# A new order of all steps, with short runs of identity transposes on TensorE, in a two-layer attention, expert and quantised-FFN kernel

## The chip, the cores and the metric

The kernel runs on one core of a Trainium2 chip. The metric is the device time in microseconds (us) of one execution. The kernel uses the five engines of the core: TensorE (PE in the profile, its weight loads PEld), VectorE (DVE), ScalarE (ACT), GpSimd (POOL) and SyncE (SP, which issues most DMAs).

## The reference

Inputs are x (4 x 256 tokens of 256 features, float32) and a memory ctx (4 x 1601 rows of 256 features) with a mask over its rows; the mask applies to the first layer alone. Cut to what matters:

```python
x = x + att1(layernorm(x))      # scores x·ctx / 16, masked, softmax over 1601 rows, times ctx
x = x + moe(layernorm(x))       # 8 experts, 2 per token: (silu(x Wg) * (x Wu)) Wd, 256 -> 256 -> 256, weighted
x = x + att3(layernorm(x))      # Q = x Wq^T; scores coef·(Q·ctx); thr = 54th largest score of the row;
                                # softmax over scores >= thr, times ctx, times Wo^T
x = x + ffn4(layernorm(x))      # h = gelu(bitlinear(x, w1)); bitlinear(h, w2), 256 -> 1024 -> 256
# bitlinear: per token, activations scaled by 127/max|.|, rounded and scaled back; weights rounded to -1, 0, 1
```

## The kernel before

**Tiles.** The 1,024 tokens are 8 tiles `t` of 128, two per batch. The 1,601 memory rows are four chunks `c` of about 400 columns for scores (`KCHUNKS`), and four units `u` of at most 4 x 128 rows for transposes and products (the last one ends with a block of 65 rows). The experts' tokens are sorted into tiles of 128 rows of one expert: group 0 holds the tokens of tiles 0 to 3, group 1 those of tiles 4 to 7, with 15 expert tiles `j` each.

**One order for all engines.** The whole program is the list `STEPS`, read from the string `ORDER`, written out by hand. A step has a name, a layer, group or tile, and a part, as `pvm.1.6.0`: the layer-1 product of tile 6, unit 0. Every engine walks the same list and issues the steps that are its own; so the list sets the order of each engine's queue, of SyncE's DMA queue too. Across engines a step waits on semaphores, whose counts are worked out from the list (`n(...)`): TensorE's product waits for ScalarE's copy of the transposes, and so on. Buffers come in rings, in the order in which the list uses them: two PSUM banks `T` for transposes, two `S` for scores, two `GU` for gate and up products, one `O` (down products, projections, router), one `A` (attention products); rings of three for gate/up weights (`wg_ring`), down weights (`wd_ring`), expert tokens (`xg`) and expert results (`y_sb`), four for gathered results (`yg`). A step that takes a place in a ring waits until the ring's earlier user is done.

**Steps by part.**

- Start and layer 1: `ldx`, `ldk`, `ldv` load token rows, chunks of the transposed memory, units of the memory (SyncE). `stats`, `aggr`, `var`, `rstd`, `norm` make the layernorm, `xT` transposes tokens (TensorE) and `xTe` copies them out. `s1` is one chunk of scores, `s1e` its eviction with the mask, `max1`/`exp1` the softmax, `pT`/`pTe` the transposes of one unit and their copy, `pvm` the unit's product, `r1`/`x1` the residual.
- Experts (layer 2): `router`, `rt1`, `rank`, `pos` choose experts and positions; `scat` writes token rows to their places in DRAM (GpSimd, indirect); `wg` and `wd` load an expert's weights and `xgl` its tokens (SyncE); `xgT`/`xgTe` transpose them, `GU` makes gate and up, `silu` and `mul` (with `upc` in group 1, where `mul` is on GpSimd) the hidden values, `down` the result, `ye` evicts it, `yst` stores it; `gat` gathers a token's result (GpSimd, indirect), `upd` adds it to the token.
- Layer 3: `qT`/`qTe` project the queries, `s3`/`s3e` make scores and evict them into one row of 1,601 (`row`). On VectorE `pairH` and `pairL` fold the row into the larger and the smaller of pairs (two rows of 801); seven rounds of `maxH` (eight largest) with `repH` (taken out) between, and four of `maxL` with `repL`, find candidates, `merge` and `thr` the 54th largest. `exp3` is the exponential, `cut` keeps what lies over the threshold, then `pT`, `pTe`, `pvm`, `aTe`, `wo`, `x3`.
- Last layer: `sq4`, `va4`, `rs4`, `cent` (centring), `xabs`, `xmx`, `xinv`, `xscl`, `xdeq`, `xmul`, `q4` (quantised activations), `q4e` (transposed copy), `up.t.h` and `gelu.t.h` (two halves of 512), `gabs`, `gmx`, `ginv`, `gdeq`, `gmul`, `h4T`/`h4e`, `dn`, `fin`, `store`. `cent`, `xmul` and `gmul` run on VectorE for the tiles of `TAIL` (6 and 7) and on ScalarE for the others; both engines raise the same semaphores, `cent_done`, `xmul_done`, `gmul_done`, and a step that uses the result waits for the count of all such steps ahead of it in the list.

**Places the diff touches.** `wg` on SyncE reads the number of the tile's expert from SBUF into a register (`value_load`, in the branch at L537); `wd` of the same tile, the next weight step in the list, uses that register. `warm.0` is one run of `WARM` = 10 identity transposes into the first `GU` bank.

## Time and profile before

| what | value |
|---|---|
| time, three runs | median 409.37 us (408.64 to 410.01) |
| profiled execution | 410.86 us, span of the profile 409.1 us |
| TensorE's granted clock, mean over the span | 0.958 of full |
| TensorE matmuls busy | 356.7 us (87%), 2124 instructions |
| TensorE weight loads busy | 284.2 us (69%) |
| VectorE busy | 286.0 us (70%), 698 instructions |
| ScalarE busy | 188.4 us (46%), 355 instructions |
| GpSimd busy | 70.7 us (17%), 151 instructions |
| DMA | 76.41 MB |

The span is the time from the first to the last instruction that the profile shows; the execution's own time is a little longer. Shares are of the span. Matmuls are pipelined, and an instruction's duration overlaps with its neighbours'.

### The profile page before, as it was taken

What the parts mean: (1) busy time and instruction counts of PE and PEld (TensorE: products, weight loads), DVE (VectorE), ACT (ScalarE), POOL (GpSimd) and SP (SyncE); (2) the same over time, 40 slices, a digit from 0 to 9 for tenths busy, and PEclk for the clock granted to TensorE, in tenths of its full rate; (3) what the DMA queues carried; (4) which work ended last, traced back from release to release, by engine and by line L of the source; (5) the groups of instructions that cost most, each with busy time, mean ns of one, the idle gap of its engine ahead of it and who ended that gap; (6) DMA issues with size and microseconds to landing.
All of it is one profiled execution on the core that took longest, in us unless ns stands there. A gap on an engine that the chain in (4) does not pass through costs nothing.

```text
span 409.1 us, 6797 instructions
## 1 busy us (share of the span) xinstructions
PE 356.7 (87%) x2124; PEld 284.2 (69%) x2124; DVE 286.0 (70%) x698; ACT 188.4 (46%) x355; POOL 70.7 (17%) x151
## 2 busy tenths in 40 slices
...
GB/s 234 282 223 102 244 351 305 290 295 188 291 316 279 261 182 108 97 232 215 271 275 242 329 287 241 211 144 10 171 106 195 6 39 34 16 249 0 73 26 53
DMA packets 70811, 76.41 MB, mean 187 GB/s; under 512 B 5356, under 2 KB 69496, under 8 KB 70776
## 3 DMA queue, kind: packets, MB, share of 16 engines
...
q14 instruction: 17, 0.14, 0.1%
...
## 4 chain that ended last, share of the span: by engine, by line
PE 46%; DVE 25%; DMA 9%; issue 9%; SPq 5%; POOL 3%; ACT 2%; ACTq 0%; POOLq 0%; DVEq 0%
PE S L943 12%; PE A L970 9%; PE GU L1026 9%; DVE cand_h L1309 4%; PE O L1036 4%; DVE fold L1321 4%; PE T L957 3%; DVE cand_l L1316 3%; PE A L974 3%; DMA xg<-xs 3%; DMA wg_ring<-Wu 2%; DMA yg<-ys,idx_u 2%; DVE fold L1326 2%; SPq L543 2%; DVE row L1345 2%
## 5 line engine op out<-in xcount | busy, mean ns | idle before, releaser
L1026 PEld LDWEIGHTS GU<-xgT,wg_ring 128*128 128x128 f32 x480 | 56.7, 192 | 6.6 <-issue 5.0
L1026 PE MATMUL GU<-xgT,wg_ring 128*128 128x128 f32 x480 | 59.1, 277 | 2.4 <-DMA wg_ring<-Wu 1.5
L693 ACT ACTIVATE pT<-T 128x512 f32<-128x512 f32 (+1 forms) x64 | 32.4, 513 | 49.7 <-PE T L957 44.1
L974 PEld LDWEIGHTS A<-pT,v_sb 128*128 128x128 f32 (+1 forms) x416 | 51.0, 198 | 5.3 <-issue 2.6
L974 PE MATMUL A<-pT,v_sb 128*128 128x128 f32 (+1 forms) x416 | 52.8, 282 | 2.0 <-DMA v_sb<-ctx 1.3
L1309 DVE MAX8 cand_h<-fold 128x8 f32<-128x801 f32 x56 | 54.4, 981 | 0.1
L943 PE MATMUL S<-k_sb,qT 128*128 128x400 f32 (+2 forms) x128 | 49.5, 526 | 4.0 <-ACT row L769 1.7
L943 PE MATMUL S<-k_sb,xT 128*128 128x400 f32 (+2 forms) x128 | 48.7, 518 | 0.8 <-ACT xT L678 0.8
L970 PE MATMUL A<-v_sb,pT 128*128 128x256 f32 (+1 forms) x208 | 48.6, 380 | 0.2 <-ACT pT L693 0.2
L1321 DVE MATCH_REPLACE8 fold<-cand_h,fold 128x801 f32<-128x801 f32 x48 | 46.8, 977 | 0.0
L957 PE MATMUL T<-ident,row 128*128 128x128 f32 (+1 forms) x208 | 34.0, 285 | 12.9 <-ACT pT L693 7.6
L1155 DVE CUSTOM_DVE_ANT_0 row<-S,mask_add 128x400 f32<-128x400 f32 (+2 forms) x32 | 18.0, 570 | 36.3 <-PE S L943 24.1
L970 PEld LDWEIGHTS A<-v_sb,pT 128*128 128x128 f32 (+1 forms) x208 | 38.2, 190 | 6.5 <-issue 0.9
L957 PEld LDWEIGHTS T<-ident,row 128*128 128x128 f32 (+1 forms) x208 | 26.3, 147 | 18.7 <-ACT pT L693 8.5
L943 PEld LDWEIGHTS S<-k_sb,qT 128*128 128x128 f32 x128 | 24.1, 200 | 20.3 <-issue 3.4
L943 PEld LDWEIGHTS S<-k_sb,xT 128*128 128x128 f32 x128 | 24.1, 197 | 15.4 <-issue 1.9
L1036 PE MATMUL O<-wd_ring,hid 128*128 128x256 f32 x120 | 31.3, 383 | 0.8 <-ACT y_sb L721 0.5
L1316 DVE MAX8 cand_l<-fold 128x8 f32<-128x801 f32 x32 | 31.5, 983 | 0.0
L592 POOL TENSOR_TENSOR rstd<-var_eps,minus_half 128x2 f32<-128x2 f32 (+1 forms) x16 | 10.2, 639 | 104.2 <-DVE var_eps L1129 104.2
L707 ACT ACTIVATE hid<-GU 128x256 f32<-128x256 f32 x30 | 11.5, 384 | 34.5 <-PE GU L1026 34.4
L769 ACT ACTIVATE row<-S 128x400 f32<-128x400 f32 (+2 forms) x32 | 16.0, 504 | 24.2 <-PE S L943 24.2
L613 POOL DMA_INDIRECT yg<-ys,idx_u x16 | 16.7, 1043 | 49.5 <-DMA ys<-y_sb 45.2
...
## 6 DMA issues: line engine op xcount, KB each, us to landing
...
```

The costliest lines, as they stand in the source:

```text
L613: pool.indirect_dma_start(yg[:, i % NYG, :], None, ys[g][:, :], bass.IndirectOffsetOnAxis(ap=idx_u[:, t, r:r + 1], axis=0)) \
L693: act.activation(pT[0:r, i % NPT, :, :].rearrange("p a s -> p (a s)")[:, 0:w], t_bank("pT", *key)[0:r, 0:w], ACT.Copy).then_inc(pTe_done, 1)
L943: mm = pe.matmul(s_bank(*step)[:, 0:w], lhs[:, k, :], k_sb[:, l // 2, c, k, 0:w], start=k == 0, stop=k == KC - 1)
L957: mm = pe.transpose(t_bank(*step)[0:r, a * P:(a + 1) * P], src[:, m * P:m * P + r], ident[:, :])
L970: mm = pe.matmul(A_bank[:, 0:D], pT[0:r, j, a, :], v[0:r, a, :], start=m == 0, stop=m == NMC - 1)
L974: mm = pe.matmul(A_bank[:, o * P:(o + 1) * P], v[0:r, a, o * P:(o + 1) * P], pT[0:r, j, a, :], start=m == 0 and o == 0, stop=m == NMC - 1 ...
L1026: mm = pe.matmul(gu_bank(*key)[:, a * F + f * P:a * F + (f + 1) * P], wg_ring[:, w % NWG, a, k, f * P:(f + 1) * P], cols[:, k, :], start=k ...
L1036: mm = pe.matmul(O_bank[:, 0:D], hid[:, i % NHID, f, :], wd_ring[:, w % NWD, f, :], start=f == 0, stop=f == F // P - 1)
L1155: dve.tensor_tensor_reduce(out=row1[:, t % 2, c0:c0 + w], in0=s_bank("s1", t, c)[:, 0:w], in1=mask_add[:, c0:c0 + w], scale=1.0, scalar=BE ...
L1309: dve.max(cand_h[:, t % 2, 8 * r:8 * r + 8], fold[:, t % 2, 0:HALF]).then_inc(maxH_done, 1)
L1316: dve.max(cand_l[:, t % 2, 1 + 8 * r:9 + 8 * r], fold[:, t % 2, HALF:RW]).then_inc(maxL_done, 1)
L1321: dve.match_replace(part, cand_h[:, t % 2, 8 * r:8 * r + 8], part, BELOW_ALL).then_inc(repH_done, 1)
```

## The change

The whole list `ORDER` is written anew: the same steps of the computation, in another order on every engine. `WARM` goes from 10 to 4 transposes, and instead of one such run the list holds `head.0` (12 transposes), `head.1` (4) and 18 runs `warm.0` to `warm.17`, 88 identity transposes in all. They write to the `T` bank whose turn is next, and so first wait, as that bank's next user does, for the user before it. As the weight loads `wg` and `wd` of a tile are no longer next to each other in the list, a function `expert_of` reads the expert's number again whenever the tile differs from that of the weight step before. ScalarE's `cent`, `xmul` and `gmul` keep the semaphores, those of VectorE (tiles 6 and 7) get their own, `cent2_done`, `xmul2_done`, `gmul2_done`, and `side` says which semaphore and which count a waiting step uses. The diff, with the order cut to five stretches:

```diff
-WARM = 10
+HEAD, WARM = (12, 4), 4
...
@@ the order: start @@
-ldx.0 stats.1.0 aggr.1.0 var.1.0 rstd.1.0 norm.1.0 warm.0 xT.1.0 xTe.1.0 ldx.2 ldk.1.0.3 ldk.1.0.1 s1.0.1 ldk.1.0.2
+ldx.0 ldk.1.0.2 ldx.2 ldx.3 ldk.1.0.0 ldk.1.0.3 ldk.1.0.1 ldx.1 stats.1.0 ldv.3.0.0 aggr.1.0 ldv.1.0.2 var.1.0
+rstd.1.0 fixed norm.1.0 stats.1.2 head.0 xT.1.0 xTe.1.0 mask.0 head.1 s1.0.2 ldv.1.0.0 ldv.1.0.1 s1.0.3 s1e.0.2
...
@@ the order: end of group 0's experts to the first pairings @@
-mul.0.13 r1.3 GU.0.14 ye.0.12 down.0.13 silu.0.14 mul.0.14 pT.1.6.3 yst.0.10 ye.0.13 pT.1.7.0 down.0.14 yst.0.11
-ldv.1.3.2 yst.0.12 ye.0.14 pvm.1.6.0 pvm.1.6.1 pTe.1.6.3 pvm.1.6.2 yst.0.13 yst.0.14 gat.1.0 gat.1.1 gat.0.0 gat.0.1
...
-rank.1 s3.0.0 rstd.3.3 s3e.0.1 pos.1 rstd.3.2 s3.0.3 scat.7.0 s3e.0.0 s3e.0.3 norm.3.2 wg.1.0 s3.1.2 norm.3.3 xT.3.2
-xTe.3.2 s3e.1.2 pairL.0 wd.1.0 xT.3.3 ldk.3.1.2 s3.1.3 s3.1.1 scat.5.0 scat.5.1 qT.2 scat.6.1 s3e.1.3 qTe.2 ldk.3.1.3
-s3.1.0 s3e.1.1 s3.2.2 xTe.3.3 scat.7.1 pairH.0 maxH.0.0 maxL.0.0 repL.0.0 ldk.3.1.0 s3e.1.0 ldk.3.1.1 s3e.2.2 maxL.0.1
-qT.3 scat.6.0 repH.0.0 scat.4.1 pairH.1 s3.2.3 wg.1.1 s3e.2.3 maxH.0.1 scat.4.0 s3.2.0 s3e.2.0 maxH.1.0 s3.2.1
-repH.0.1 repH.1.0 pairL.1 xgl.1.0 maxH.0.2 qTe.3 xgl.1.1 s3e.2.1 s3.3.3 xgT.1.0 maxH.1.1 xgTe.1.0 repH.0.2 xgT.1.1
...
+down.0.14 yst.0.13 ye.0.14 yst.0.14 pvm.1.6.1 ldv.3.0.1 pT.1.6.3 pT.1.7.0 pTe.1.6.3 pvm.1.6.3 pTe.1.7.0 gat.0.0
+pT.1.7.1 x1.6 pT.1.7.2 pvm.1.7.0 pTe.1.7.2 gat.0.1 pTe.1.7.1 gat.1.0 pvm.1.7.2 gat.1.1 upd.0.0 pT.1.7.3 pvm.1.7.1
+pTe.1.7.3 upd.0.1 stats.3.0 aggr.3.0 pvm.1.7.3 var.3.0 ldv.3.2.1 rstd.3.0 xT.2.2 x1.7 ldk.3.0.1 gat.2.0 norm.3.0
+xTe.2.2 ldk.3.0.3 stats.2.3 xT.3.0 xTe.3.0 upd.1.0 aggr.2.3 qT.0 var.2.3 rstd.2.3 qTe.0 gat.3.0 norm.2.3 router.2
+xT.2.3 gat.3.1 rt1.2 s3.0.2 xTe.2.3 upd.1.1 router.3 s3e.0.2 stats.3.1 s3.0.1 aggr.3.1 rt1.3 s3e.0.1 var.3.1 rank.1
+rstd.3.1 s3.0.0 pos.1 gat.2.1 s3.0.3 s3e.0.0 upd.3.0 wd.1.1 scat.6.1 s3e.0.3 upd.2.0 pairH.0 wg.1.2 scat.5.0 upd.3.1
+maxH.0.0 scat.6.0 pairL.0 wg.1.1 norm.3.1 scat.5.1 stats.3.3 xT.3.1 repH.0.0 wd.1.2 xTe.3.1 scat.7.1 maxL.0.0 qT.1
+wg.1.3 maxH.0.1 scat.4.0 repL.0.0 qTe.1 scat.4.1 s3.1.1 repH.0.1 scat.7.0 maxL.0.1 upd.2.1 maxH.0.2 s3.1.0 s3e.1.1
+ldk.3.1.1 repL.0.1 s3.1.3 s3e.1.0 repH.0.2 maxL.0.2 s3.1.2 xgl.1.2 maxH.0.3 xgl.1.1 warm.4 xgl.1.4 s3e.1.2 repH.0.3
+s3e.1.3 ldk.3.1.3 ldk.3.1.2 pairL.1 xgT.1.2 maxH.0.4 xgTe.1.2 xgl.1.3 xgT.1.1 xgTe.1.1 GU.1.2 xgl.1.0 maxL.1.0
+repH.0.4 GU.1.1 upc.1.2 wg.1.0 stats.3.2 silu.1.2 aggr.3.3 aggr.3.2 pairH.1 mul.1.2 maxH.0.5 xgT.1.3 wd.1.3 upc.1.1
+down.1.2 silu.1.1 xgTe.1.3 var.3.2 repL.0.2 mul.1.1 xgT.1.4 GU.1.3 wg.1.4 xgTe.1.4 rstd.3.2 ye.1.2 repH.0.5 norm.3.2
...
@@ the order: last expert products to the pairing of tile 4 @@
-maxH.2.6 ldv.3.1.1 ye.1.13 yst.1.12 maxL.3.1 pTe.3.1.1 mul.1.14 merge.2 down.1.14 ye.1.14 ldv.3.1.3 pvm.3.1.0 pT.3.1.2
-rc3.1 maxH.3.1 yst.1.13 wo.0 thr.2 repL.3.1 repH.3.1 exp3.2 pvm.3.1.1 maxL.3.2 yst.1.14 ldv.3.1.2 gat.4.0 maxH.3.2
-pT.3.1.3 pTe.3.1.2 pvm.3.1.2 cut.2.0 gat.4.1 x3.0 pT.3.2.0 repH.3.2 ldk.3.2.0 upd.4.0 pTe.3.1.3 pvm.3.1.3 repL.3.2
-gat.5.0 pTe.3.2.0 upd.4.1 cent.0 aTe.1 gat.5.1 pT.3.2.1 maxH.3.3 wo.1 gat.6.0 upd.5.0 pvm.3.2.0 sq4.0 stats.3.4
-upd.5.1 va4.0 aggr.3.4 stats.3.5 rs4.0 var.3.4 rstd.3.4 x3.1 ldv.3.2.2 aggr.3.5 gat.7.0 pTe.3.2.1 xabs.0 sq4.1
-norm.3.4 repH.3.3 xT.3.4 xTe.3.4 qT.4 var.3.5 maxL.3.3 maxH.3.4 pT.3.2.2 xmx.0 gat.6.1 upd.7.0 upd.6.0 repH.3.4
-upd.6.1 qTe.4 ldv.3.2.3 rstd.3.5 norm.3.5 s3.4.1 s3e.4.1 s3.4.0 s3.4.3 s3e.4.0 stats.3.6 xinv.0 s3e.4.3 s3.4.2
-maxH.3.5 aggr.3.6 gat.7.1 pTe.3.2.2 s3e.4.2 upd.7.1 repH.3.5 xT.3.5 xTe.3.5 nmax.3 qT.5 qTe.5 ldv.3.3.0 stats.3.7
-maxH.3.6 pairH.4 merge.3 xscl.0 ldv.3.3.2 s3.5.0 s3e.5.0 s3.5.2 cent.1 aggr.3.7 maxH.4.0 s3.5.3 pvm.3.2.1 rc3.2
...
+repH.2.5 down.1.14 ldv.3.1.2 repH.3.3 pT.3.1.2 ye.1.14 pT.3.1.1 yst.1.14 pTe.3.1.2 maxH.2.6 down.1.13 pTe.3.1.1
+maxH.3.4 pvm.3.1.1 ye.1.13 yst.1.13 merge.2 rt2.2 ldk.3.2.2 thr.2 repL.3.2 exp3.2 pT.3.1.3 wo.0 repH.3.4 pvm.3.1.2
+pTe.3.1.3 cut.2.0 gat.4.0 gat.4.1 maxH.3.5 pT.3.2.0 pvm.3.1.3 x3.0 gat.6.0 pT.3.2.2 aTe.1 ldv.3.2.3 repH.3.5 pTe.3.2.0
+wo.1 ldk.3.2.3 pTe.3.2.2 gat.5.0 ldv.3.3.0 upd.4.0 sq4.0 pvm.3.2.0 maxL.3.3 ldk.3.2.1 ldk.3.2.0 gat.6.1 upd.4.1
+stats.3.4 pvm.3.2.2 aggr.3.4 var.3.4 x3.1 rstd.3.4 sq4.1 gat.5.1 norm.3.4 cent.1 upd.6.0 xT.3.4 maxH.3.6 pT.3.2.1
+xTe.3.4 nmax.3 va4.1 qT.4 gat.7.0 merge.3 thr.3 xabs.1 upd.5.0 warm.11 qTe.4 upd.6.1 va4.0 exp3.3 gat.7.1 s3.4.3
+stats.3.6 upd.5.1 rs4.1 stats.3.5 cent.0 s3.4.1 cut.3.0 rs4.0 s3e.4.3 s3.4.0 s3e.4.1 rc3.2 upd.7.0 xmx.1 aggr.3.5
+s3.4.2 var.3.5 s3e.4.0 upd.7.1 rstd.3.5 pTe.3.2.1 xabs.0 stats.3.7 norm.3.5 warm.16 s3e.4.2 aggr.3.6 aggr.3.7 xinv.1
+pT.3.2.3 xT.3.5 pairH.4 pTe.3.2.3 xTe.3.5 qT.5 pairL.4 pvm.3.2.1 maxH.4.0 qTe.5 maxL.4.0 s3.5.3 repH.4.0 repL.4.0
...
@@ the order: the last threshold and what follows @@
-repH.7.5 maxL.7.3 maxH.7.6 up.4.0 merge.7 ldv.3.6.3 thr.7 cut.7.0 va4.5 cut.7.1 pTe.3.6.0 pvm.3.6.0 pT.3.6.1 cent.5
-rs4.5 cut.7.3 pT.3.6.2 pTe.3.6.1 xabs.5 cut.7.2 pvm.3.6.1 up.4.1 pT.3.6.3 pTe.3.6.2 xmx.5 pvm.3.6.2 gelu.4.0 xinv.5
-xdeq.5 rc3.6 xscl.5 gabs.3.0 ldv.3.7.1 pTe.3.6.3 pvm.3.6.3 aTe.6 wo.6 pT.3.7.0 x3.6 pTe.3.7.0 gmx.3 store.2 pT.3.7.1
-ldv.3.7.3 cent.6 pTe.3.7.1 ginv.3 pvm.3.7.0 xmul.5 gelu.4.1 xabs.6 q4.5 gabs.4.0 gmx.4 pT.3.7.2 q4e.5 ginv.4 sq4.6
-va4.6 pvm.3.7.1 rc3.7 gmul.3 pT.3.7.3 rs4.6 xmx.6 up.5.0 xinv.6 pTe.3.7.2 up.5.1 xscl.6 gmul.4 xmul.6 pTe.3.7.3 h4T.3
-ldv.3.7.2 gelu.5.1 pvm.3.7.2 gelu.5.0 pvm.3.7.3 store.1 xdeq.6 h4e.3 gabs.5.0 aTe.7 gmx.5 ginv.5 q4.6 wo.7 gdeq.5 x3.7
...
+repH.7.5 ldv.3.7.3 gelu.3.0 h4T.2 maxL.7.3 aTe.6 q4e.4 wo.6 h4e.2 maxH.7.6 x3.6 merge.7 sq4.6 dn.2 thr.7 cut.7.0
+cent.5 va4.6 gelu.3.1 up.4.0 cut.7.1 rs4.6 pT.3.7.0 gdeq.1 xabs.5 up.4.1 pTe.3.7.0 pT.3.7.1 xmx.5 cut.7.2 xdeq.5
+pvm.3.7.0 gdeq.2 xdeq.4 cent.6 gelu.4.0 fin.2 pTe.3.7.1 xinv.5 gabs.3.0 gelu.4.1 pT.3.7.2 dn.1 gabs.4.0 pTe.3.7.2
+store.2 pvm.3.7.2 gmx.3 gmx.4 ginv.4 cut.7.3 gmul.4 xabs.6 xmx.6 rc3.7 xdeq.6 xscl.5 fin.1 pT.3.7.3 xmul.5 pvm.3.7.1
+ginv.3 xinv.6 gmul.3 xscl.6 xmul.6 pTe.3.7.3 store.1 q4.5 pvm.3.7.3 q4e.5 h4T.3 aTe.7 q4.6 up.5.0 h4e.3 wo.7 gelu.5.0
...
+SIDE = {side: {step: i + 1 for op in ("cent", "xmul", "gmul")
+               for i, step in enumerate(s for s in STEPS if s[0] == op and (s[1] in TAIL) == side)} for side in (False, True)}
...
+_next = 0
+for _step in STEPS:
+    if _step[0] in ("head", "warm"):
+        T_USE[_step] = min(_next, len(T_BY) - 1)
+    elif _step in T_USE:
+        _next += 1
...
+        def side(op, t):
+
+            done = {"cent": (cent_done, cent2_done), "xmul": (xmul_done, xmul2_done), "gmul": (gmul_done, gmul2_done)}[op]
+            return done[t in TAIL], SIDE[t in TAIL][op, t]
...
+            chosen = {}
+
+            def expert_of(g, j):
+
+                if (g, j) not in chosen:
+                    chosen.clear()
+                    sp.wait_ge(tile_done, n("pos", g))
+                    chosen[g, j] = sp.value_load(tile_e[0:1, g, j:j + 1], min_val=0, max_val=E - 1)
+                return bass.ds(chosen[g, j], 1)
...
+                    expert = expert_of(g, j)
                     if op == "wg":
-                        if g < NG:
-                            sp.wait_ge(tile_done, n("pos", g))
-                            expert = sp.value_load(tile_e[0:1, g, j:j + 1], min_val=0, max_val=E - 1)
                         i = WG_USE[step]
...
-                elif op == "warm":
-                    for _ in range(WARM):
-                        pe.transpose(GU_bank[0][:, 0:P], ident[:, :], ident[:, :])
+                elif op in ("head", "warm"):
+                    t_free(step)
+                    for _ in range(HEAD[key[0]] if op == "head" else WARM):
+                        pe.transpose(t_bank(*step)[:, 0:P], ident[:, :], ident[:, :])
...
-                    pe.wait_ge(xmul_done, n("xmul", t))
+                    pe.wait_ge(*side("xmul", t))
...
-                       .then_inc(cent_done, 1)
+                       .then_inc(cent2_done, 1)
```

## Rows read from the trace of the kernel before

**Rows 1.** Busy time of each engine by stretch of the span (us from its start).

```profile
core 0: us, PE busy (x) PEld busy (x) DVE busy (x) ACT busy (x) POOL busy (x), PEclk, DMA share, GB/s
96.89:149.86 52.97, 51.48 (x367) 46.06 (x366) 16.25 (x53) 27.16 (x58) 0.72 (x1) 1.00 0.87 274
149.86:175.80 25.94, 23.44 (x126) 18.58 (x125) 15.66 (x73) 8.43 (x18) 11.64 (x14) 1.00 0.28 87
175.80:192.17 16.37, 14.22 (x55) 8.20 (x54) 16.27 (x25) 5.32 (x12) 7.76 (x8) 1.00 0.82 264
192.17:253.83 61.66, 57.88 (x417) 51.43 (x418) 58.65 (x95) 33.28 (x77) 12.59 (x18) 1.00 0.88 274
253.83:280.81 26.98, 21.74 (x122) 17.08 (x120) 20.55 (x47) 10.30 (x21) 11.02 (x13) 0.87 0.46 141
280.81:380.70 99.89, 75.34 (x457) 58.80 (x458) 99.79 (x188) 50.70 (x87) 8.60 (x24) 0.86 0.27 84
380.70:395.14 14.44, 13.08 (x111) 11.58 (x109) 10.13 (x35) 10.02 (x18) 1.46 (x6) 1.00 0.19 61
395.14:409.10 13.96, 8.34 (x74) 5.81 (x72) 9.24 (x27) 6.43 (x11) 1.47 (x6) 1.00 0.14 48
```

**Rows 2.** VectorE in order of time, three instructions (start us, us).

```profile
218.29 1.89 DVE L1345 SCALAR_TENSOR_TENSOR row<-row,thr,fold 128x1601 f32<-128x1601 f32 x1 [3.01 <-ACT fold L780]
...
280.81 1.00 DVE L1300 TENSOR_TENSOR fold<-row 128x801 f32<-128x801 f32 x1 [2.18 <-ACT row L769]
...
380.52 0.18 DVE L1339 TENSOR_REDUCE thr<-split_min 128x1 f32<-128x28 f32 x1
```

**Rows 3.** Pieces of the chain that ended last (start us, us, work).

```profile
21.13 1.34 PE S L943 x4
...
23.35 1.73 PE A L970 x8
...
196.74 1.78 PE GU L1026 x16
...
198.53 0.86 PE O L1036 x4
...
270.62 2.05 PE O L1052 x8
...
273.51 6.73 PE S L943 x16
...
387.46 1.79 PE A L974 x16
```

**Rows 4.** TensorE in order of time, its first transposes of tokens.

```profile
7.15 1.12 PE L925 MATMUL T<-ident,xn 128*128 128x128 f32 x4 [0.52 <-DVE xn L1144]
```

**Rows 5.** Groups by line (busy us, mean ns; idle before them, and what ended it).

```profile
L613 POOL DMA_INDIRECT yg<-ys,idx_u x16 | 16.7, 1043 | 49.5 <-DMA ys<-y_sb 45.2 <-issue 3.1 <-DVE x_res L1267 1.2
...
L1144 DVE TENSOR_SCALAR xn<-x_res,mv,rstd 128x256 f32<-128x256 f32 x24 | 9.2, 411 | 2.7 <-POOL rstd L592 2.6
...
L1267 DVE SCALAR_TENSOR_TENSOR x_res<-yg,w_top,x_res 128x256 f32<-128x256 f32 x16 | 7.4, 476 | 12.0 <-DMA yg<-ys,idx_u 11.9
```

**Rows 6.** SyncE's queue, 109 to 111 us, then its waits, 101 to 146 us.

```profile
109.08 0.41 SPq L543 DMA_DIRECT2D wg_ring<-Wu  x1
109.59 0.42 SPq L550 DMA_DIRECT2D wd_ring<-Wd  x1
110.77 0.38 SPq L543 DMA_DIRECT2D wg_ring<-Wg  x1
...
SPq L550 <- PE O L1036: 2.8, 5, 1.0
SPq L531 <- ACT y_sb L721: 2.5, 2, 1.3
SPq L525 <- PE T L1005: 0.3, 1, 0.3
```

**Rows 7.** ScalarE and VectorE in order of time, two instructions of the last stretch.

```profile
389.35 1.14 ACT L832 ACTIVATE gel<-gel,ginv 128x1024 f32<-128x1024 f32 x1
...
392.08 1.22 DVE L1418 TENSOR_REDUCE gabs<-gel 128x1 f32<-128x1024 f32 x1 [2.15 <-ACT gel L826]
```

170 lines of the change are left out of this document (84 added, 86 removed).

## Prediction

> **What bounds the kernel now.** I read the busy time by stretch first [rows 1], then what ended VectorE's idle times [rows 2], then prices from the chain of work that ended last [rows 3]. Three regimes show. Up to 149.86 us TensorE sets the pace: it is busy in 51.5 of the 53.0 us of group 0's experts. From the first pairing (175.80, `pairL.0`) to the last threshold (`thr.7`, 380.70) VectorE does: 204.9 us, of which 16.27 + 58.65 + 20.55 + 99.79 = 195.3 are busy [rows 1]. Its idle 9.6 us lie almost wholly in two places: 3.0 us in group 1's experts (the first cut waits for ScalarE's exponential) and 6.4 us between the last expert product and the first pairing of tile 4 (gathers, then scores) [rows 1, 2]. From `thr.7` a chain of small steps over all engines needs 28.4 us. So an order is worth something if it starts the pairings earlier, fills the 9.6 us, or shortens the last 28.4.
>
> For TensorE I don't count busy time but start-to-start times: a chunk of scores 1.34, gate and up of one expert tile 1.78, down 0.86, one unit of a layer-1 product 1.73, of a layer-3 product 1.79 [rows 3]; that is 0.11 us for a matmul of 128 columns, so 0.45 for four transposes. A token transpose pair is then 0.22, a query projection (eight matmuls) 0.89. In group 1's stretch TensorE counts as busy for 57.9 of 61.7 us [rows 1], though its work by these prices is only 55.0 (part 2). The Trainium skill (Perfetto Trace Analysis, Identifying the Most-Contended Engine) calls the busy time of matmuls a poor measure of TensorE's headroom, since they are pipelined. By busy time that stretch would grow to 57.9 + 11.2 = 69.1 us, and the sum would come out 1.5 us lower than mine.
>
> **Part 1: start to first pairing.** The steps ahead of it hardly change. Sixteen transposes replace ten at the start, where four took 1.12 us [rows 4] against 0.45 at full pace; I give that -0.4. `warm.1` and `warm.0` (eight transposes, 0.9 us) stand where group 0's first tokens are waited for; I count half, +0.45. What moves: two units of the layer-1 product (`pvm.1.6.0`, `pvm.1.6.2`) come before group 0's last down product instead of behind it, 2 x 1.73 = +3.5 us before the gathers can start. Against it, tile 0 is gathered first, so its update needs two gathers, not four: each is 1.04 us on GpSimd [rows 5] and 0.2 to the next, -2.5. Sum +1.0. Bounds: -1.5 (the moved products fit into the 1.5 us that TensorE is idle there and the gathers still gain) to +4.4 (no gain by the gathers, and the queue cost below shows).
>
> SP's queue is the cover that could fail. Weights of one tile are no longer issued next to each other, so the expert's number is read 28 times instead of 15 in group 0 and 30 times instead of 15 in group 1 (counted in the order). One read lies in the 0.76 us between a down weight's issue and the next gate weight's, against 0.10 between two plain issues: 0.66 us [rows 6]. Group 0 pays 13 x 0.66 = 8.6 us. SP's listed waits in 101 to 146 us are 2.8 + 2.5 + 0.3 = 5.6 us [rows 6], and TensorE gets 3.9 us more to do there: 9.5 us of room. Just hidden; without cover, at most +4 (in the bound). What is queued behind a late weight is everything on SP: token tiles, result stores. In group 1, 15 x 0.66 = 9.9 us stands against 11.2 us of added TensorE work (next part). I cost it at nothing there.
>
> **Part 2: first pairing to pairing of tile 4.** Today 16.4 + 61.7 + 27.0 = 105.0 us [rows 1]. The first 16.4 (scatters, then the first token tile) stay: position lookup and eight scatters keep their order. But TensorE today spends this wait on scores of tiles 1 and 2 and on projections, about 15.7 us of work; the new order has 8.3 us there. The rest goes into the expert stretch: five more chunks of scores (`s3.2.*`, `s3.3.3`: 6.7), two projections (1.8), two transposes of x (0.45), `pvm.3.1.0` and its transposes (2.2): 11.2 us. By the prices of rows 3 the stretch holds 15 x (1.78 + 0.86 + 0.22) = 42.9, plus three score chunks 4.0, six transpose steps 2.3, one tile's product 5.8 = 55.0 us today, in 61.7. The new one holds 66.2. Unknown is the loss between steps: nothing (66.2), or today's ratio 61.7/55.0 (74.2). Today's stretch is also held by weights and SP, so I take the ratio of group 0's stretch, where TensorE alone sets the pace: 49.7 us of the same prices in 53.0 [rows 1, 3]. 66.2 x 53.0/49.7 = 70.6: +8.9.
>
> The last 27.0 us shorten. The projection of tile 4 took 2.05 and its scores 6.73 us, against 0.89 and 5.36 at the prices above [rows 3], since the granted clock averages 0.87 in this stretch [rows 1], i.e. it falls to the lower level for a part. `warm.11` sits exactly there; I credit it with the whole 2.5. Further, VectorE takes `stats.3.4` right after the second update and not behind a maximum and another update: about -1.3. So 23.2: -3.8. Bounds 22 to 27.
>
> Pairing of tile 4 then comes 16.4 + 70.6 + 23.2 = 110.2 us after the first one, +5.2 (ends: +0 with 66.2 and 22; +12.6 with 74.2 and 27). Can VectorE be the later one? Its work in the stretch was 16.3 + 58.7 + 20.6 = 95.5; the new order adds what it no longer does before the first pairing, two updates of 0.48, three norms of 0.41 [rows 5], their statistics and weights (together about 4.4), and `cut.3.0` of 1.9 [rows 2] with `thr.3` and small steps (together 2.9). 102.8 is less than 110.2: TensorE decides, and VectorE is idle 7.4 us.
>
> **Part 3: tile 4 to the last threshold.** VectorE has no idle time here [rows 1]. `cut.3.0` and what goes with it left for part 2 (-2.9), two results (`fin.1`, `fin.2`) leave for the tail (-0.9), tile 6's residual comes in (+0.6): -3.2, taken as -3.0. Ends: -3.2 to +0.5, if pairing of tile 5 has to wait for its scores. Thirteen of the 18 runs of transposes lie in or behind this part, where VectorE holds everything: `warm` steps there cost nothing and give nothing.
>
> **Part 4: the tail.** Tile 6 is finished before `thr.7`; its product (5.8 us of TensorE) leaves the tail, so the last residual `x3.7` should come earlier. But two halves of tile 4's GELU, `gmul.4`, `xmul.5`, `gmul.3` now stand ahead of tile 7's last transpose copy on ScalarE, the GELU scaling at 1.14 each [rows 7]; adding up ScalarE's list gives 13.4 us instead of 14.4: -1.0. Behind `x3.7` the maximum of tile 5 (`gabs.5.0`, 1.22) and `gmul.5` (1.14) [rows 7] now stand on the way to tile 7's quantised product and GELU: +2.3, less 0.3 for what waits anyway. Sum +1.0, ends -2 and +3. The per-engine semaphores change neither count nor number of waits: nothing.
>
> **Sum.** +1.0 + 8.9 - 3.8 - 3.0 + 1.0 = +4.1 us on the profiled execution of 410.86 us (span 409.1 and 1.8 around it). That one is 1.5 us above the median of 409.37, so the forecast for the median is 409.4 + 4.1 = 413.5 us.
>
> **The rivals.** (a) *Faster*: TensorE runs group 1 packed, with no loss between steps: 66.2 instead of 70.6, so -4.4, and the start gains as by its lower bound, half of it, -1.2: 413.5 - 5.6 = 407.9, to 406 with a shorter tail. For it: VectorE's order is denser, and 6.7 us of the old stretch went to weights and SP. Against it: no stretch here runs with less than 6% loss. It decides below 106 us between the two pairings. Chance 0.27. (b) *No change*: the loss is half of what I take and the start costs nothing, 413.5 - 2.2 - 1.0 = 410.3, down to 408.5. Chance 0.14. (c) *The transposes don't hold the clock*: the 2.5 us in the gather stretch come back, 416. For it: TensorE is idle between gathers and projection longer than one run of four (0.45) fills. The Trainium skill (TensorE: Matmul & The Clock Gate, Part 1) has the slow clock as the idle state and sustained activity as what releases it. By that page the runs would hold the clock only where they fill the waits. Chance 0.09. (d) *SP becomes the bound in group 0*: the first pairing slips by 4 more, 417.5. Chance 0.10. My own case, 411 to 416, has 0.40.
>
> **Numbers.** A difference of 0.3% (1.2 us) is what this measurement can tell from none. Slower (above 410.6): 0.40 + 0.09 + 0.10 = 0.59; same 0.14; faster 0.27. The range 405 to 420 leaves out 0.1 on either side: below, the gains of part 1, 2 and 4 together; above, today's loss ratio with a queue that shows.
>
> **What would show it.** TensorE near idle for half of the wait for scatters, then a group 1 stretch of about 70 us from first token transpose to last down product; pairing of tile 4 about 110 us after the first pairing, VectorE idle some 7 us, mostly ahead of it, and under 1 us from there to the last threshold; clock 1.0 in tile 4's scores; 58 reads of the expert's number on SP, with few late weights; from `thr.7` to the end 29 us. I am wrong if group 1 takes under 66 us, if the first pairing moves by more than 3 us, or if the tail falls under 27.

## The result and the profile after

The changed kernel takes 415.65 us (median of four runs, 413.93 to 416.19) where the kernel before takes 409.0: a ratio of 1.0162, 95% interval 1.0121 to 1.0202. A later series gave 413.31 against 409.12, ratio 1.0174 (1.0096 to 1.0252). Medians are of all executions and ratios of the fast ones alone (within 1.5% of their kernel's fastest); the profiles without the runs and with less work for VectorE, further down, are of slow ones (418.98 and 417.48 us). By the ratios the changed kernel is slower by some 7 us; the forecast was 413.5, slower by 4.1. The first profile is of the 413.93 us execution, span 412.2 us, only 3.1 us above the span of before, whose profiled execution was itself 1.5 us above its median.

Busy time of the changed kernel by the stretches of [rows 1], cut at the same events, but that the first row there begins 0.3 us later (columns as there; PEclk is TensorE's granted clock as a share of full):

```profile
core 0: us, PE busy (x) PEld busy (x) DVE busy (x) ACT busy (x) POOL busy (x), PEclk, DMA share, GB/s
96.67:154.26 57.59, 55.19 (x383) 49.24 (x381) 14.39 (x52) 29.90 (x63) 0.72 (x1) 1.00 0.85 260
154.26:179.53 25.27, 21.68 (x106) 16.17 (x105) 12.06 (x55) 6.68 (x14) 10.52 (x12) 0.93 0.43 131
179.53:194.70 15.17, 10.18 (x30) 6.24 (x31) 15.13 (x25) 2.36 (x6) 7.36 (x8) 0.77 0.85 262
194.70:265.96 71.26, 68.44 (x476) 59.61 (x476) 69.52 (x119) 39.37 (x91) 12.45 (x20) 1.00 0.80 243
265.96:287.07 21.11, 19.31 (x124) 15.67 (x125) 17.93 (x47) 11.74 (x22) 12.26 (x15) 1.00 0.56 179
287.07:384.15 97.08, 75.74 (x480) 59.59 (x484) 96.95 (x184) 44.18 (x81) 5.66 (x19) 0.95 0.30 98
384.15:396.93 12.78, 12.67 (x108) 11.21 (x108) 8.73 (x31) 9.48 (x18) 2.76 (x7) 1.00 0.07 22
```

Row by row against [rows 1]: group 0's experts are longer, the wait for scatters (third row) is a little shorter with TensorE busy 10.2 us and not 14.2, group 1's experts take 71.3 and not 61.7, the gathers give 5.9 us back, VectorE's last tiles 2.8, and ScalarE's part of the tail 1.7. Behind the last residual (396.93 to the end at 412.2) 1.3 are lost again. A second profile of the same kernel (410.8 us), second to sixth row:

```profile
151.90:175.26 23.36, 20.00 (x105) 15.04 (x105) 12.06 (x55) 6.69 (x14) 10.54 (x12) 1.00 0.45 140
175.26:191.40 16.14, 11.24 (x30) 6.82 (x31) 15.47 (x25) 2.10 (x5) 7.37 (x8) 0.68 0.74 239
191.40:262.91 71.51, 68.24 (x478) 59.56 (x476) 69.17 (x118) 39.33 (x91) 12.52 (x20) 1.00 0.79 243
262.91:283.79 20.88, 19.31 (x124) 15.68 (x125) 17.92 (x47) 11.75 (x22) 11.89 (x15) 1.00 0.57 182
283.79:382.70 98.91, 78.08 (x483) 60.69 (x484) 97.02 (x184) 44.21 (x81) 5.69 (x19) 0.93 0.29 97
```

Expert stretch and gathers repeat within 0.3 us. The stretch from group 0's last product to the first pairing took 23.4 instead of 25.3, with the granted clock at 1.00 instead of 0.93, and the last threshold came 1.9 us later after tile 4's pairing, with VectorE's busy time equal (97.0). The wait for scatters took 1.0 us more. So one profile can't stand for the kernel, and the explanation below uses all that there are.

| part | forecast | first profile | second profile |
|---|---|---|---|
| start to first pairing | +1.0 | +3.7 | -0.5 |
| to the pairing of tile 4 | +5.2 | +2.5 | +3.5 |
| to the last threshold | -3.0 | -2.8 | -1.0 |
| to the end | +1.0 | -0.4 | -0.3 |
| sum against the profile of before | +4.1 | +3.1 | +1.7 |

Measured from the median of before instead of its profiled execution, the two sums are 1.5 us larger, 4.6 and 3.2. In the second profile group 0's experts begin 1.6 us earlier than in the first, which is part of its -0.5.

### The profile page after: what moved, and what is told of

It reads as the page before. It is cut to its first block, busy times and chain, and to the rows that moved or that the text cites. A ratio compares the mean times of both kernels' runs of the same rounds, so it can differ in the third digit from the quotient of the medians.

```text
span 412.2 us, 7060 instructions
## 1 busy us (share of the span) xinstructions
PE 365.0 (89%) x2197; PEld 291.9 (71%) x2202; DVE 287.1 (70%) x698; ACT 187.9 (46%) x355; POOL 68.8 (17%) x151
## 4 chain that ended last, share of the span: by engine, by line
PE 44%; DVE 24%; issue 12%; DMA 9%; ACT 5%; SPq 3%; POOL 2%; ACTq 0%; POOLq 0%; DVEq 0%
PE S L969 11%; PE A L996 8%; PE GU L1052 6%; DVE fold L1347 6%; DVE cand_h L1335 5%; PE A L1000 5%; PE O L1062 4%; PE T L983 3%; DVE fold L1352 2%; DVE cand_l L1342 2%; DMA mask_u<-mask 2%; DMA xg<-xs 2%; DMA yg<-ys,idx_u 1%; DVE row L1371 1%; DVE fold L1328 1%
## 5 line engine op out<-in xcount | busy, mean ns | idle before, releaser
L969 PE MATMUL S<-k_sb,qT 128*128 128x400 f32 (+2 forms) x128 | 52.5, 551 | 7.9 <-ACT row L794 3.6
L1000 PE MATMUL A<-pT,v_sb 128*128 128x128 f32 (+1 forms) x416 | 53.2, 282 | 1.0 <-ACT pT L718 0.9
L996 PE MATMUL A<-v_sb,pT 128*128 128x256 f32 (+1 forms) x208 | 49.8, 381 | 1.0 <-DMA v_sb<-ctx 0.9
L969 PEld LDWEIGHTS S<-k_sb,qT 128*128 128x128 f32 x128 | 25.2, 209 | 24.8 <-issue 9.2
L983 PE MATMUL T<-ident,row 128*128 128x128 f32 (+1 forms) x208 | 32.0, 276 | 1.6 <-DVE row L1371 1.6
L983 PEld LDWEIGHTS T<-ident,row 128*128 128x128 f32 (+1 forms) x208 | 25.4, 143 | 7.8 <-issue 4.6
L617 POOL TENSOR_TENSOR rstd<-var_eps,minus_half 128x2 f32<-128x2 f32 (+1 forms) x16 | 10.2, 643 | 118.2 <-DVE var_eps L1155 118.0
L1272 DVE TENSOR_TENSOR hid<-hid,GU 128x256 f32<-128x256 f32 x15 | 6.3, 419 | 30.6 <-ACT hid L732 30.6
```

The costliest lines, as they stand in the source:

```text
L969: mm = pe.matmul(s_bank(*step)[:, 0:w], lhs[:, k, :], k_sb[:, l // 2, c, k, 0:w], start=k == 0, stop=k == KC - 1)
L983: mm = pe.transpose(t_bank(*step)[0:r, a * P:(a + 1) * P], src[:, m * P:m * P + r], ident[:, :])
L996: mm = pe.matmul(A_bank[:, 0:D], pT[0:r, j, a, :], v[0:r, a, :], start=m == 0, stop=m == NMC - 1)
L1000: mm = pe.matmul(A_bank[:, o * P:(o + 1) * P], v[0:r, a, o * P:(o + 1) * P], pT[0:r, j, a, :], start=m == 0 and o == 0, stop=m == NMC - 1 ...
```

## The experiments

**Theory and rivals.** The theory was the prediction's: TensorE's work moved into group 1's stretch sets the pairing of tile 4. Rivals: VectorE's amount of work sets it; SyncE's extra reads set the start; the runs of transposes cost instead of helping. The time ratios below are against the kernel before; the changed kernel stands at 1.016 to 1.017.

**Without the runs.** The order without `warm.0` to `warm.17`.

```diff
-... qTe.4 and others, with warm.0 to warm.17 between them
+... the same steps without them; head.0 and head.1 stay
```

> The changed kernel without its 18 runs of four transposes; the 16 at the start stay. If the runs hold TensorE's clock where I said (the gathers of group 1), the granted clock falls there again, tile 4's scores take 6.7 us instead of about 5.4, and the time rises by about 2.5 us over the changed kernel's: some 2.2% above the kernel before. If they fill waits only and hold nothing, the time stays within 1 us of the changed kernel's (1.4 to 1.9% above before). If they cost, because each takes its turn at a T bank, the time falls by 1 us or more.

Ratio 1.0211 (1.0147 to 1.0275). The gather stretch, and TensorE in order of time from tile 4's token transposes (first line) over its projection to its scores:

```profile
265.16:290.95 25.79, 21.60 (x119) 16.90 (x118) 18.21 (x46) 11.61 (x22) 12.38 (x15) 0.87 0.47 148
```

```profile
279.33 0.41 PE L948 MATMUL T<-ident,xn 128*128 128x128 f32 x2 [2.35 <-DVE xn L1168]
...
280.28 2.02 PE L1076 MATMUL O<-xT,wq_sb 128*128 128x128 f32 x8
283.01 7.37 PE L967 MATMUL S<-k_sb,qT 128*128 128x399 f32 x16 [0.71 <-ACT qT L781]
```

The same place in the changed kernel:

```profile
277.61 0.38 PE L950 MATMUL T<-ident,xn 128*128 128x128 f32 x2
...
278.51 1.13 PE L1078 MATMUL O<-xT,wq_sb 128*128 128x128 f32 x8
279.48 0.60 PE L955 MATMUL T<-ident 128*128 128x128 f32 x4
280.35 5.62 PE L969 MATMUL S<-k_sb,qT 128*128 128x399 f32 x16 [0.27 <-ACT qT L783]
```

The third line is `warm.11`. With the runs the projection takes 1.13 and the scores 5.62 us; without them 2.02 and 7.37, near what they took before [rows 3], and the granted clock of the stretch is again 0.87. The stretch is 4.7 us longer without runs (25.79 against 21.11).

But the order of the lines doesn't let the runs account for that. `warm.11` starts behind the projection, and the projection is already slow without it; from the last expert product to the projection neither list has a run. What differs ahead of it is a wait of TensorE, 2.35 us, for tile 4's normed tokens, whose gathers came later in this profile. Behind that wait the clock fell. Three other profiles of the changed order, with all runs, wait there too (1.80, 2.02 and 2.08 us, in the experiments below), keep a clock of 1.00 and take 22.6 to 23.6 us for the stretch; against these the fall costs 2.2 to 3.2 us, and the rest of the 4.7 is the wait. One kernel with `warm.11` and `warm.16` in their places lost the clock all the same (the start of before, below). The Trainium skill (TensorE: Matmul & The Clock Gate, Part 1) has the engine's own activity decide its clock, and the trace agrees as far as the fall stands behind the idle time. The time moved by 0.4 to 0.5%, 2 us, inside the intervals. So it isn't shown that the runs hold the clock in the changed kernel, and rival (c) stays open as a mechanism.

**Half of the scores.** Layer 3's scores of tiles 2 and 3 leave out half of the features.

```diff
-for k in range(KC):
+ks = 1 if l == 3 and t in (2, 3) else KC
+for k in range(ks):
```

> The changed kernel, but layer 3's scores of tiles 2 and 3 take only the first of their two matmuls (half of the features is left out of them). TensorE loses 8 x 0.67 = 5.4 us of work in group 1's stretch, with no step moved. If TensorE's work there sets the pairing of tile 4, as my prediction has it, the stretch of 70.9 us shortens by some 5 us, the pairing comes 4 us earlier (VectorE's idle time ahead of it is all that can be won), and the time is 4 us (1.0%) below the changed kernel's, near 0.6% above before. If VectorE's work sets it, the stretch may shorten, but the pairing moves by less than 1.5 us, and the time stays within 0.4% of the changed kernel's.

**Less work for VectorE.** For tiles 0 to 3 the third removal from the lower half (`repL`) takes 16 of its 801 columns.

```diff
-part = fold[:, t % 2, HALF:RW]
+part = fold[:, t % 2, HALF:RW] if r < 2 or t >= 4 else fold[:, t % 2, HALF:HALF + 16]
```

> The changed kernel, but for tiles 0 to 3 the last of three removals from the lower half works on 16 columns instead of 801, so VectorE has about 4 x 0.9 = 3.6 us less to do ahead of the pairing of tile 4 (the candidates of these tiles' last round are wrong by it). If VectorE's work sets the time from the first pairing on, the pairing and the end come 3 to 3.6 us earlier: 0.8 to 0.9% below the changed kernel. If TensorE sets it, VectorE is idle for that time instead, and the time stays within 0.3% of the changed kernel's.

Half of the scores: 1.0087 (1.0051 to 1.0124). Less for VectorE: 1.0138 (1.0086 to 1.0189). Their stretches from first pairing to tile 4's pairing, half of the scores first:

```profile
175.41:190.57 15.16, 10.20 (x31) 6.25 (x31) 15.13 (x25) 2.35 (x6) 7.36 (x8) 0.77 0.82 261
190.57:260.17 69.60, 63.19 (x460) 56.62 (x460) 68.12 (x115) 39.05 (x91) 13.02 (x20) 1.00 0.80 248
260.17:283.73 23.56, 19.54 (x127) 15.93 (x126) 19.00 (x50) 11.46 (x21) 13.66 (x15) 1.00 0.51 162
```

```profile
175.94:192.25 16.31, 10.38 (x31) 6.40 (x31) 15.99 (x26) 2.77 (x6) 7.36 (x8) 0.79 0.74 240
192.25:263.00 70.75, 67.91 (x476) 59.62 (x476) 67.58 (x123) 38.94 (x89) 13.17 (x20) 1.00 0.80 245
263.00:285.86 22.86, 19.54 (x127) 15.93 (x126) 16.58 (x41) 11.48 (x21) 13.31 (x15) 1.00 0.52 166
```

From pairing to pairing these are 108.3 and 109.9 us, against 107.5 and 108.5 in the changed kernel. With 5.4 us less for TensorE the expert stretch shrank by 1.7, and the gather stretch grew by 2.5: nothing came through. In both kernels TensorE waited 2.0 to 2.1 us there for tile 4's tokens, as in neither profile of the changed kernel. With VectorE's busy time down to 100.2 us (sum of the three rows; 102.6 in the changed kernel) it was idle 9.8 of these us instead of 5.0. So the pairing follows neither amount alone; that the lists of the two engines hold each other up is my reading, not shown. The times say a little more for TensorE: with half of the scores 0.8% less than the changed kernel, near what the theory said (1.0%), though the one profile doesn't show where; with less for VectorE 0.2 to 0.4%. What exactly sets this pairing stays open.

**The start of before.** The list of before up to `xgT.1.0`, then the changed one.

```diff
-ldx.0 ldk.1.0.2 ldx.2 ... xgl.1.1 ... (changed order, to group 1's first token transpose)
+ldx.0 stats.1.0 aggr.1.0 ... s3e.2.1 s3.3.3 (order of before), then the steps left, in the changed order
```

> The order of before up to group 1's first token transpose, then the new order, so the scores of tiles 2 and 3 and two projections again stand in the wait for the scatters, and the two layer-1 products behind group 0's last down product. If the loss comes from this part, as I think (first pairing +3.7 us, group 1's stretch +9.6, of which the gathers give back 5.9), the stretch takes 61 to 63 us again, and pairing of tile 4 comes some 3 to 5 us earlier than before: 403 to 406 us, 0.8 to 1.5% faster than the kernel before. Rival: VectorE's amount of work sets the time from the first pairing on, and TensorE's moved work costs nothing; then only the first pairing's 3.7 us come back, and the time is within 0.5% of the kernel before.

Ratio 1.0027 (0.9989 to 1.0064). Rival's number, not mine: the scores are back in the wait, but the stretch is not back at 62 us:

```profile
173.71:189.84 16.13, 13.99 (x55) 8.28 (x54) 16.03 (x24) 5.31 (x12) 7.76 (x8) 1.00 0.82 268
189.84:257.84 68.00, 61.52 (x436) 55.36 (x436) 64.54 (x103) 33.98 (x78) 11.57 (x18) 0.97 0.79 240
257.84:282.51 24.67, 21.05 (x127) 17.26 (x126) 19.08 (x47) 11.58 (x21) 12.69 (x15) 0.93 0.49 158
```

By the prices of the prediction it holds 57.3 us of TensorE work (55.0 and one more unit of a product with its transposes) and takes 68.0, a loss of 10.7; in the changed kernel 66.2 take 71.3. So the 8.9 us that differ between the two cost 3.3 (71.3 less 68.0): the scores had filled waits of the new expert order. The other 6.3 of the 9.6 us come with the rest of the order. TensorE's listed waits in the 68.0 us are for ScalarE's hidden values (2.8) and tokens (1.6), then smaller ones, none for weights, and the clock was 0.97; which of these the new order causes was not tried.

In the last row the runs `warm.11` and `warm.16` stand where the changed kernel has them, and the clock fell to 0.93 all the same, behind a wait of 1.90 us:

```profile
272.31 0.41 PE L949 MATMUL T<-ident,xn 128*128 128x128 f32 x2 [1.90 <-DVE xn L1169]
...
273.24 1.95 PE L1077 MATMUL O<-xT,wq_sb 128*128 128x128 f32 x8
...
275.90 6.04 PE L968 MATMUL S<-k_sb,qT 128*128 128x399 f32 x16
```

**Before up to tile 4.** The list of before up to `pairH.4`, then the changed one.

> The order of before up to the pairing of tile 4, then the new order. It tells what the last two parts of the new order are worth alone. By the two profiles they are worth 2.8 + 0.4 us, but 2.9 of it is tile 3's cut, which stands ahead of the pairing in the new order only; with the old start it stays behind it. So I expect no gain: -1 to +1 us against the kernel before. If the new tail is better in itself, about 3 us faster (0.7%).

Ratio 1.0176 (1.0123 to 1.0228): 6 to 7 us slower, outside both expectations. The seam makes waits of its own:

```profile
DVE xabs L1418 <- ACT xn L818: 3.8, 1, 3.8
DVE row L1370 <- ACT fold L804: 3.5, 2, 2.3
```

and the part behind it took 100.69 us where the changed kernel's two profiles have 97.1 and 98.9. As a measure of the last two parts alone it is of no use.

**Reads once; reads twice.** The changed kernel with each expert's number kept, and the kernel before with the number read again for each down weight.

```diff
-                    chosen.clear()
```

```diff
+if g < NG:
+    expert = sp.value_load(tile_e[0:1, g, j:j + 1], min_val=0, max_val=E - 1)
 i = WD_USE[step]
```

> The changed kernel with each expert's number read once on SyncE and kept (30 reads instead of 58). If SyncE's queue sets the end of group 0's experts, as the chain of the changed kernel suggests (its last loads of memory units go out at 150 us, behind the last weights), the first pairing comes 1.5 to 4 us earlier and the time falls by as much, to 0.6 to 1.2% above the kernel before. If the reads are hidden, as I predicted, it stays within 0.3% of the changed kernel's.

> The kernel before, in which the down weight of each tile reads the expert's number a second time: 60 reads instead of 30, each 0.66 us, 9.9 us more on SyncE in each group. If SyncE's waits hide them, as I predicted, group 0's stretch stays within 1 us of its 52 to 53.5 us and the time within 0.4% of before. If SyncE's queue is the bound there, group 0's stretch grows by 3 us or more, and the time by 1% or more.

Reads once: 1.0123 (1.0067 to 1.0179). Reads twice, in the order of before: 1.0233 (1.0169 to 1.0297). The expert stretches of groups 0 and 1, reads once first:

```profile
94.90:150.24 55.34, 54.86 (x384) 49.51 (x382) 14.47 (x52) 29.79 (x63) 0.72 (x1) 1.00 0.90 268
...
192.58:264.91 72.33, 67.88 (x478) 59.63 (x476) 69.97 (x119) 39.49 (x91) 12.54 (x20) 1.00 0.78 241
```

```profile
97.32:152.79 55.47, 52.59 (x366) 45.88 (x367) 15.33 (x53) 27.37 (x58) 0.72 (x1) 1.00 0.87 263
...
195.19:263.97 68.78, 59.88 (x418) 52.15 (x417) 60.00 (x96) 33.17 (x77) 11.72 (x18) 0.98 0.80 245
```

In the order of before, 15 reads more in each group cost 2.2 us in group 0 (55.5 against 53.3 by the same cut) and 7.1 in group 1 (68.8 against 61.7): its queue can't hide them there, and in group 1 TensorE waits 5.1 us for gate and up weights (1.5 before). In the changed order keeping the numbers shortens group 0's stretch by about 1.2 us (55.3; six profiles of that order have 55.5 to 57.6, mean 56.6, so one reading doesn't settle it) and group 1's not at all (72.3 against 71.3 and 71.5), where TensorE has more to do. The time falls by 0.4 to 0.5%, not clear of noise. I estimate from both that some 1 to 2 us of the change's loss are these reads; the 4 us of rival (d) are not seen.

**Products back.** `pvm.1.6.0` and `pvm.1.6.2` behind `down.0.14`.

> The changed kernel with the two layer-1 products (tile 6, units 0 and 2) behind group 0's last down product again. By my prediction's reckoning the gathers start 3.5 us earlier and the first pairing follows: 173 to 175 us instead of 175.4 to 179.5, and the time falls by some 3 us (0.7%). Rival: the first pairing hangs on the chain of products, last residual, router and positions, which TensorE reaches no sooner; then group 0's stretch ends 3.5 us earlier, but the pairing stays within 1 us, and so does the time.

Ratio 1.0182 (1.0111 to 1.0254). First pairing at 178.21 us, where the changed kernel's two profiles have 179.53 and 175.26 and my reckoning had 173 to 175:

```profile
94.91:150.69 55.78, 52.66 (x369) 46.69 (x368) 14.50 (x52) 29.68 (x63) 0.72 (x1) 1.00 0.89 266
150.69:178.21 27.52, 24.88 (x121) 19.02 (x120) 11.96 (x55) 6.69 (x14) 10.70 (x12) 0.94 0.40 125
```

Taking 3.5 us of TensorE work out of group 0's stretch shortened it by 0.8 only, against the mean of the six: TensorE was idle for 3.1 us of it, in the six for 0.5 to 2.4. The work came back behind it. The rival holds for the pairing; that the stretch would end 3.5 us earlier, which it said too, did not come.

**The changed kernel again; checks later.** The second is the changed order with `xabs.2`, `gabs.0.0`, `gmx.0` and `xabs.4` moved back on VectorE.

```diff
-xabs.2 thr.5 maxH.6.3 repL.6.0     gabs.0.0 maxH.7.0 gmx.0 repL.6.1 maxH.6.5     xabs.4 repH.7.3 gabs.2.0 maxH.7.4 xmx.4
+thr.5 maxH.6.3 repL.6.0 xabs.2     maxH.7.0 repL.6.1 maxH.6.5 gabs.0.0 gmx.0     repH.7.3 gabs.2.0 maxH.7.4 xabs.4 xmx.4
```

> The changed kernel once more, with a second profile. The first one had no VectorE idle time between the pairing of tile 4 and the last threshold, and it was the fastest of its executions; four other profiles of the same order there show 1.3 to 4.7 us of waits at three last-layer steps. If that part is where the rest of the measured loss lies, a second profile has such waits in most executions (97.1 us plus 1 to 5), and the time is again 1.2 to 2.0% above before.

> The changed kernel with four short VectorE steps (the maximum of tile 2's and tile 4's centred values, the first maximum of tile 0's GELU and what follows it) two or three selection steps later in VectorE's list. If the changed order loses there because VectorE stands at steps whose inputs come late in some executions, the part from tile 4's pairing to the last threshold takes 97 to 98 us, and the time is 1 to 3 us (0.3 to 0.7%) below the changed kernel of this call. If those waits are chance of the profiles, or come back at the next step, it is as fast as the changed kernel, within 0.3%.

Again: 1.0174 (1.0096 to 1.0252). Checks later: 1.0117 (1.0054 to 1.0179), medians 413.31 and 412.36 on the same chip. What VectorE waited for between tile 4's pairing and the last threshold (us in total, times, longest), in the changed kernel again and then in the one with the products back, whose list is the same there:

```profile
DVE xabs L1419 <- ACT xn L819: 1.5, 1, 1.5
DVE gabs L1444 <- ACT gel L851: 0.4, 1, 0.4
```

```profile
DVE xabs L1419 <- ACT xn L819: 2.7, 2, 1.5
DVE gabs L1444 <- ACT gel L851: 1.9, 1, 1.9
```

With the checks later 0.3 us of it is left, and the part takes 97.9 us although the granted clock is as low as in the second profile:

```profile
DVE gabs L1444 <- ACT gel L851: 0.3, 1, 0.3
```

```profile
151.21:178.95 27.74, 24.80 (x106) 18.40 (x105) 11.99 (x56) 6.68 (x14) 10.95 (x12) 0.82 0.38 118
...
286.31:384.21 97.90, 77.02 (x483) 59.97 (x484) 97.31 (x184) 43.96 (x81) 5.66 (x19) 0.93 0.30 98
```

The time moved the way expected, by 0.2 to 0.6%, within the intervals: shown in the trace, not settled by the times.

**Before, filled; and with runs.** The kernel before, with VectorE's list reordered at the places of [rows 2], then also with six runs around tile 4's projection, twelve transposes at the start and the separate semaphores.

```diff
-cut.0.0 maxL.1.3 ... maxH.1.6      cut.2.0 x3.0 repH.3.2 upd.4.0 repL.3.2 upd.4.1 maxH.3.3 upd.5.0 stats.3.4 ...
+maxL.1.3 maxH.1.6 cut.0.0 ...      repH.3.2 cut.2.0 x3.0 repL.3.2 maxH.3.3 maxL.3.3 repH.3.3 upd.4.0 maxH.3.4 upd.4.1 stats.3.4 ...
+warm.0 warm.1 warm.2 xT.3.4 ... warm.3 qT.4 warm.4 warm.5      (the second kernel only)
```

> The kernel before with only VectorE's list reordered at three places, so that steps which are ready stand ahead of the ones it waited for (tile 0's cut, tile 2's cut, the first two updates of tile 4, and tile 4's layernorm ahead of other tiles' steps; one squaring on ScalarE moves behind tile 4's projection). If VectorE sets the time from the first pairing to the last threshold, the time follows its idle time there: 9.65 us before, some 4 expected, so 5 to 6 us or 1.3% faster than before. If TensorE sets it, the idle time comes back ahead of tile 4's pairing, and the time stays within 0.4% of before.

> The same, with six runs of four identity transposes around tile 4's projection, where TensorE waits for gathers, the sixteen at the start, and the semaphores for each engine. If short runs hold the clock there, tile 4's projection and scores take 0.9 and 5.4 instead of 2.05 and 6.7 us, the pairing of tile 4 comes up to 2.5 us earlier still, and the time is 1.6 to 2.0% below before. If they don't, it is as fast as the same order without runs, within 0.3%.

Filled: 1.0025 (0.9988 to 1.0062). With runs: 0.9966 (0.993 to 1.0003), median 405.49 against 408.18. Expert stretch and gathers, without and with runs:

```profile
191.90:254.44 62.54, 57.71 (x417) 51.52 (x418) 60.75 (x98) 33.38 (x77) 12.79 (x18) 1.00 0.86 270
254.44:279.07 24.63, 20.58 (x122) 16.34 (x120) 19.84 (x45) 10.18 (x21) 10.38 (x13) 0.93 0.50 155
```

```profile
190.31:252.47 62.16, 57.74 (x417) 51.46 (x418) 61.78 (x99) 33.38 (x77) 12.74 (x18) 1.00 0.88 272
252.47:275.34 22.87, 21.43 (x145) 17.72 (x144) 19.03 (x45) 10.19 (x21) 11.33 (x13) 1.00 0.54 168
```

From first to fourth-tile pairing 103.2 and 101.0 us against 105.0, so 1.8 and 4.0 us in the traces; the median of the first gives none of it. With runs it is the fastest kernel tried, 0.3% under before by the ratio, though the interval touches no change, and 2% under the changed one. Filling VectorE's waits alone didn't pay what the rival promised (1.3%). TensorE at tile 4's tokens and scores, without and with runs:

```profile
268.86 0.41 PE L925 MATMUL T<-ident,xn 128*128 128x128 f32 x2 [1.38 <-DVE xn L1144]
...
272.18 6.32 PE L943 MATMUL S<-k_sb,qT 128*128 128x400 f32 x16
```

```profile
264.43 1.47 PE L954 MATMUL T<-ident 128*128 128x128 f32 x12
...
269.22 5.54 PE L968 MATMUL S<-k_sb,qT 128*128 128x400 f32 x16
```

Here three runs stand in the wait itself and fill it, and the clock stays at 1.00 where it fell without them. That is one profile of each, but the only pair in which the runs can account for the clock. The second kernel's time is 0.6% under the first's; it has the other two differences besides.

## Why the prediction came out as it did

**Start to first pairing (+1.0).** Group 0's stretch, over six profiles of the changed order (55.5 to 57.6 us, mean 56.6) and five of the order before (53.3 by the same cut, 53.9, 52.9, 53.1, 52.6; mean 53.2), grew by 3.4; I had +3.5 for the two products. The step that failed is the -2.5 of the gathers. In the first profile the pairing moved by 3.7 us, more than the 3 that I had named as a sign of being wrong. From last product to first pairing the order of before takes 25.1 to 25.9 us, always at clock 1.00. The changed order takes 23.2 and 23.4 at 1.00, so the 2 us gain is there; at 0.93 it takes 25.0 to 25.3, and 27.7 at 0.82. Four of its six profiles have such a fall. Ahead of the fall in the first profile TensorE paused 0.61, 0.52 and 0.62 us between transposes, projection and router; the order of before paused 0.30 and 0.62 there. The second profile has the same pauses and no fall: they allow it and don't force it. In the mean the gathers give 0.4. I had looked at the clock where it fell before, not where it might fall now. SyncE's cover, "just hidden" by my reckoning, left some 1 to 2 us open by the estimate above.

**Pairing to pairing of tile 4 (+5.2).** Measured +2.5 and +3.5, inside the ends (the lower one, 16.4 + 66.2 + 22, is -0.4 and not +0). The wait took 15.2 and 16.1 us (taken as 16.4), the expert stretch 71.3 and 71.5 (70.6), the gathers 21.1 and 20.9 (23.2, with a lower bound of 22). VectorE's work came out as summed, 102.6 us for 102.8. The prices held in the changed order too; three pieces of the chain that ended last, after:

```profile
187.14 7.05 PE S L969 x16
...
216.81 1.35 PE S L969 x4
...
219.27 1.79 PE GU L1052 x16
```

The first of them is tile 1's scores in the wait, 7.05 us and not 5.36, at a clock of 0.77: TensorE near idle for a third of the wait let its clock fall there as well. By TensorE's busy time, which the Trainium skill (Perfetto Trace Analysis, Identifying the Most-Contended Engine) calls a poor measure, the expert stretch would have been 69.1 us; it was 71.3, so the trace agrees.

The step that failed here is the gathers' term (-3.8; measured -5.9 and -6.1), its reason more than its size. I gave the 2.5 us of the slow clock to `warm.11`, which stands behind the projection, and took 1.3 us off TensorE's wait for tile 4's tokens. Before, TensorE waits 2.5 us there, and the clock falls behind it:

```profile
269.44 0.66 PE L925 MATMUL T<-ident,xn 128*128 128x128 f32 x2 [2.52 <-DVE xn L1144]
```

In the changed kernel's two profiles two units of a product (32 matmuls, 3.73 us) stand ahead of these transposes where one stood, the tokens are ready when they end, and TensorE doesn't wait. That takes off the 2.5 us; the projection and scores at the full clock take off another 2.2. So the clock held, but not for the reason that I gave. Where the tokens came later, it held in three profiles of this order and fell in two (the start of before, and without runs); why it does the one or the other there stays open.

For the expert stretch the right total rests on a weaker cause than I gave, and is in part luck: the moved scores account for some 3.3 us of the longer stretch, and it takes its length from the whole expert order. The ratio 53.0/49.7 that gave 70.6 gives 61.1 for the start of before (57.3 us of work), which took 68.0, and 64.8 for half of the scores (66.2 less 5.4), which took 69.6.

**Tile 4 to the last threshold (-3.0).** -2.8 in the first profile, the rest of the time less. "VectorE has no idle time here" was a property of the order of before: four profiles of that order take 99.89 or 99.90 us, at clocks of 0.86 to 0.88. The changed order has the work out (97.0 us busy), but puts three last-layer steps close behind steps of ScalarE, and VectorE stands there in most executions. It took 97.1 to 101.9 us in seven profiles of that list (mean 99.5). The two longest have the lowest clock (0.90), but half of the scores took 99.96 at 0.95, so the clock alone doesn't say how long it stands. That is the second step that failed, and it is part of why the median lost more than the first profile did.

**The tail (+1.0).** -0.4 and -0.3. To the last residual 1.7 us are won (I had 1.0), behind it 1.3 lost (I had 2.0): both terms had the right sign. The semaphores for each engine were not tried alone.

**What remains.** Ahead of group 0 -0.9 (its experts begin at 95.5 us in the mean of the six profiles, at 96.4 in that of the five; I had +0.05 there), then +3.4 and -0.4, part 2 +3.0, part 3 -0.4 (mean of the seven), tail -0.4: +4.3 us on the profile of before, 5.8 on its median, where the ratios give some 7. Both medians lie in the forecast's own case, 411 to 416, in part by luck, for other reasons than it gave: two gains that I counted in full (the gathers of group 0, the last tiles) came in some executions only, and two losses came out smaller (part 2, tail).
